# A gated recurrent attention layer in fp32 halves: the gates' projection whole ahead of attention, the layer norm two tiles earlier, and other orders at the seam and the end

**Trace summary.** How to read it: one execution, slowest core, us unless ns; L and a number is a source line. 1 busy time by engine, 2 the same in 40 slices (tenths; PEclk the granted TensorE clock), 3 DMA queues, 4 the chain that set the end, 5 groups by cost and what they waited for, 6 DMA issues and landing times.

```text
span 1844.0 us, 29973 instructions
## 1 busy us (share of the span) xinstructions
PE 1797.1 (97%) x8389; PEld 1476.6 (80%) x8389; DVE 1432.0 (78%) x2675; ACT 1250.0 (68%) x2425; POOL 1363.7 (74%) x1071
## 2 busy tenths in 40 slices
PE   7898999999999999999899999999999999999997
PEld 5677888888888888888788888888888888888874
DVE  4566888778787878778688888877787888777886
ACT  4655777677676767676576677677776777667664
POOL 3235878878787878787688978778787877778775
PEclk9989999999999999999999999999999999999999
DMA  8223222232322322222444313222231323222223
GB/s 261 103 81 98 63 81 77 62 81 79 81 79 62 86 54 100 56 86 80 137 133 129 122 55 89 80 75 70 72 90 47 91 68 91 68 78 70 73 87 114
DMA packets 88767, 161.68 MB, mean 88 GB/s; under 512 B 9616, under 2 KB 10976, under 8 KB 88704
## 3 DMA queue, kind: packets, MB, share of 16 engines
q1 hardware_dynamic: 87984, 159.16, 29.1%
q0 software_dynamic: 720, 1.77, 0.3%
HBM read 147.78 MB, written 13.11 MB: 87 GB/s over the span
## 4 chain that ended last, share of the span: by engine, by line
PE 92%; DVE 3%; issue 1%; ACT 1%; DMA 1%; POOL 1%; SPq 0%; DVEq 0%; ACTq 0%
PE pO L542 20%; PE pG L542 19%; PE pQ L542 19%; PE pK L542 10%; PE pY L542 10%; PE pS L542 5%; PE pC L542 5%; PE pZ L542 4%; DMA raw<-wstream 1%; PE pK L614 1%; PE pK L601 1%; DVE wl L1181 0%; DVE small L1398 0%; DVE xl L1181 0%; ACT sg L864 0%
## 5 line engine op out<-in xcount | busy, mean ns | idle before, releaser
L542 PE MATMUL pO<-wh,yq 128*128 128x512 f32 (+1 forms) x1029 | 347.3, 398 | 3.7 <-DVE sinT L1292 3.0
L1616 POOL TENSOR_TENSOR wl<-raw,wh 128x512 fp32r<-128x512 f32 x214 | 286.0, 1356 | 8.4 <-ACT wh L864 8.4
L1193 DVE SCALAR_TENSOR_TENSOR pS<-pS,scal,gb 128x128 f32<-128x128 f32 x512 | 145.1, 352 | 188.6 <-PE pS L542 144.9
L1601 POOL TENSOR_TENSOR yw<-yw,s 128x512 f32<-128x512 f32 x128 | 165.6, 1294 | 166.5 <-ACT yw L864 165.9
L1606 POOL TENSOR_TENSOR yq<-yw,yq 128x512 fp32r<-128x512 f32 x127 | 194.2, 1529 | 103.4 <-ACT yq L864 100.1
L542 PEld LDWEIGHTS pO<-wh,yq 128*128 128x128 f32 (+1 forms) x1029 | 194.7, 189 | 51.1 <-issue 5.3
L542 PE MATMUL pG<-xh,wh 128*128 128x512 f32 (+1 forms) x516 | 213.3, 413 | 0.0
L1587 POOL TENSOR_TENSOR q<-tq,tr 128x512 f32<-128x512 f32 x128 | 172.5, 1348 | 51.2 <-DVE tr L1235 51.1
L542 PE MATMUL pG<-xh,wl 128*128 128x512 f32 (+1 forms) x516 | 203.5, 394 | 0.0
L542 PE MATMUL pO<-wl,yq 128*128 128x512 f32 x512 | 203.1, 397 | 0.0
L1597 POOL TENSOR_TENSOR qe<-q,gb 128x512 f32<-128x512 f32 x128 | 198.5, 1551 | 4.6
(11 more groups left out here) (263 smaller groups left out, 4632.2 us busy)
## 6 DMA issues: line engine op xcount, KB each, us to landing
raw<-wstream SPq DMA_DIRECT2D x224, 256.0 KB, 5.3
gb<-decay_rows SPq DMA_DIRECT2D x128, 256.0 KB, 3.9
gb<-decay_exps SPq DMA_DIRECT2D x128, 256.0 KB, 4.9
acc<-x SPq DMA_DIRECT2D x16, 256.0 KB, 8.2
fg<-gate_layer SPq DMA_DIRECT2D x13, 256.0 KB, 5.2
fx<-x SPq DMA_DIRECT2D x13, 256.0 KB, 6.1
out<-fg SPq DMA_DIRECT2D x13, 256.0 KB, 2.0
x_hi<-xh SPq DMA_DIRECT2D x2, 1024.0 KB, 5.1
```

The source lines that it names most:

```text
L542: return nc.tensor.matmul(o, l, r, start=start, stop=stop)
L1193: last = stt(out=pS[:, c], in0=pS[:, c], scalar=scal_v[:, DT, s, h:h + 1], in1=dec[:, c], op0=ALU.mult, op1=ALU.mult)
L1601: tt(heads(yw[:, :]), heads(yw[:, :]), chunk_of(s_v, s), ALU.mult).then_inc(g_t, 1)
L1616: tt(slab(wl, k), part(raw, slot), slab(wh, k).bitcast(F32), ALU.subtract).then_inc(w_lo_done, 1)
```

**Old kernel.**

- measured, median of 3: 1843.67 us
- profiled execution: 1846.22 us, span 1844.0 us
- busy: PE, DVE, ACT, POOL: 1797.1, 1432.0, 1250.0, 1363.7 us
- share of the chain that ended last: PE, DVE: 92%, 3%
- PE busy in 0:200 us of the span: 174.54 us, granted clock 0.94
- PE busy in 200:900: 700.00 us, clock 1.00
- PE busy in 900:950: 44.60 us, clock 0.93
- PE busy in 950:1790: 839.27 us, clock 1.00
- PE busy in 1790:1844: 38.65 us, clock 0.92
- granted clock in 60:80, 80:100, 1828:1836, 1836:1844: 0.83, 0.95, 0.75, 0.71
- DVE's wait for the DMA `fx<-x` in 1780:1844: 1.8 us, once

**Computes.**

```python
xn = layernorm(x)                                    # x: 2 x 1024 x 512
q, k, v = rope(xn @ Wq.T), rope(xn @ Wk.T), xn @ Wv.T   # 32 heads of q, 8 of k and v, D = 128
dt = softplus(xn @ Win.T + dt_bias);  g = dt * -exp(A_log_bias)
G = cumsum(g within chunks of 128)
scores = q_c @ k_c.T;  decay = where(causal, exp(G_i - G_j), 0)
y_intra = (scores * decay) @ (v * dt)
cstates = (k_c * exp(G_last - G)).T @ (v * dt)       # scanned over chunks: state * exp(G_last) + cstates
y = y_intra + (q_c * exp(G)) @ state_before
y = y / sqrt(mean(y*y) + eps) * gnorm_w
gate = xn @ Wg.T
s = (y * gate * sigmoid(gate)) @ Wo.T
ffn = silu(xn @ kernel + bias + the LoRA terms picked by the gates)
out = x + s * ffn
```

**Modification.** Five things move; no arithmetic of the result changes.

- In every step the second half of the gates' projection (`gates_end`) comes ahead of attention and no longer behind it.
- In the first step of all, the keys' projection comes ahead of the chunk state.
- Ahead of the loop, statistics and normalisation run two tiles further ahead (`n + 2`), from round 1 on.
- Where the first batch ends, the two reloads of x are issued behind the weight slabs of their step. In the last group the reloads of the last four final tiles are issued together at step CU, with one pair of buffers more (`raw`, four slabs).
- The last output projection goes to its own bank (pQ) from y halves of its own (vsh, vsl), and the product and the sum of the last prepared tile are split and moved.

```diff
--- before.py
+++ after.py
@@ -236,10 +236,10 @@
         gb_in = [sem(f"gb_in{i}") for i in range(2)]
         x_out = [sem(f"x_out{i}") for i in range(2)]
         x_back = [sem(f"x_back{i}") for i in range(2)]
-        fin_in = [sem(f"fin_in{i}") for i in range(5)]
+        fin_in = [sem(f"fin_in{i}") for i in range(6)]
         cum_out = sem("cum_out")
         gl_out = [sem(f"gl_out{i}") for i in range(2)]
-        out_out = [sem(f"out_out{i}") for i in range(5)]
+        out_out = [sem(f"out_out{i}") for i in range(6)]
 
         pe_names = ("scores", "qproj", "oproj", "y", "kproj", "vproj", "cstate", "sumsq", "ktrans", "vtrans",
                     "gproj", "oproj_half")
@@ -285,9 +285,9 @@
 
             return WO + NEXT.index(k)
 
-        OWN = TILES - 3
+        OWN = TILES - 4
         LAST_SLAB = KERN + (BATCH * GROUPS - 1) * SLABS + QGKV + 3
-        own = [part(t, i) for t in (cosT, sinT, raw) for i in range(2)]
+        own = [part(t, i) for t in (cosT, sinT) for i in range(2)] + [part(raw, i) for i in range(RING)]
 
         def fin_slot(k):
 
@@ -432,21 +432,19 @@
                         tile_back(j, s)
                     elif end and s > 2 and not (last and s > CU):
                         tile_back(j, s - 1)
-                    if end and j + 1 < BATCH and s % CU == 0:
-                        sp.wait_ge(pe_g, after(T + s + CU - 1)); sp.wait_ge(pe_kp, after(G * 2 + s // CU))
-                        sp.wait_ge(pe_vp, after(G * 2 + s // CU))
-                        x_unit_back(s // CU)
-                    if last and s > CU:
-                        if s == CU + 1:
-                            for c_ in range(CH - 3, CH):
-                                tile_back(j, c_)
-                            tile_back(j, CU)
+                    if last and s == CU:
+                        for c_ in range(CU, CH):
+                            tile_back(j, c_)
                     if j > 0 and isinstance(g, int) and g == 0 and s == 0:
                         tile_back(j - 1, CH - 1)
                     ms = [m for _, m in (replaced(0, last) + o_late if s == 0 else []) + replaced(s + 1, last)]
                     for m in ms:
                         src = (m - WO) * P if m >= WO and end else (g * SLABS + QGKV + m) * P
                         slab_load(N + m, SLOT[m], BACK[m], wstream[bass.ds(src, P), :])
+                    if end and j + 1 < BATCH and s % CU == 0:
+                        sp.wait_ge(pe_g, after(T + s + CU - 1)); sp.wait_ge(pe_kp, after(G * 2 + s // CU))
+                        sp.wait_ge(pe_vp, after(G * 2 + s // CU))
+                        x_unit_back(s // CU)
                     if end and s > 1:
                         store(j, s - 2)
                     if j > 0 and isinstance(g, int) and g == 0 and s < 2:
@@ -529,7 +527,7 @@
                 sp.sem_inc(passed, 1)
                 sp.wait_ge(out_out[i], (OWN + 1 - i) // 2 * 16)
                 sp.sem_inc(passed, 1)
-            for i in range(2, 5):
+            for i in range(2, 6):
                 sp.wait_ge(out_out[i], 16)
                 sp.sem_inc(passed, 1)
 
@@ -640,16 +638,18 @@
                 mm(pZ[:, :], ones_r[:, :], sh[:, :], True, False)
                 mm(pZ[:, :], ones_r[:, :], sl[:, :], False, True).then_inc(pe_ss, 1)
 
-            def output(t, n):
+            def output(t, n, pO=pO, parts=None):
 
                 pe.wait_ge(a_yh, after(t)); pe.wait_ge(g_yl, after(t))
-                pe.wait_ge(v_acc, after(t - 1))
+                if parts is None:
+                    pe.wait_ge(v_acc, after(t - 1))
+                yh_, yl_ = parts or (yh, yl)
                 for h in range(R):
                     if n is not None:
                         pe.wait_ge(w_lo_done, after(n + h))
                     cols = slice(h * C, (h + 1) * C)
                     w = slice((QGKV + h) * 512, (QGKV + h + 1) * 512)
-                    last = mm3(pO[:, :], yh[:, cols], yl[:, cols], wh[:, w], wl[:, w], h == 0, h == R - 1)
+                    last = mm3(pO[:, :], yh_[:, cols], yl_[:, cols], wh[:, w], wl[:, w], h == 0, h == R - 1)
                     if h == 1:
                         last.then_inc(pe_oh, 1)
                 last.then_inc(pe_o, 1)
@@ -696,24 +696,24 @@
                         if late:
                             scores(t, s, u)
                         gates_begin(t + CU, h, usb, weights(2 * h + 1))
-                    if late:
+                    if ahead:
                         gates_end(h, usb)
                     attention(t, s, K + s, u, pY, (v_yg, after(t - 1)))
-                    if ahead and not late:
-                        gates_end(h, usb)
                     if not late:
                         output(t - 1, N if s == 1 else None)
                     if ahead and h == 3:
                         values_transpose(un)
+                    if late:
+                        keys(un, usb, weights(KEYS))
                     if s < KEPT:
                         chunk_state(K + s, s, u)
                     sum_squares(t)
-                    if ahead and h == 0:
+                    if ahead and h == 0 and not late:
                         keys(un, usb, weights(KEYS))
                     if ahead and h == 2:
                         values(un, usb, weights(VALUES))
                 if last:
-                    output(T + CH - 1, None)
+                    output(T + CH - 1, None, pQ, (vsh, vsl))
 
             def x_transpose(n):
 
@@ -942,6 +942,10 @@
                 act.wait_ge(v_yg, after(t))
                 act.wait_ge(pe_o, after(t - 1))
                 f(yh[:, :], yw[:, :], ACT.Copy).then_inc(a_yh, 1)
+
+            def last_y_hi(t):
+                act.wait_ge(v_yg, after(t)); act.wait_ge(pe_cs, after(ALL_STEPS // CH * KEPT - 1))
+                f(vsh[:, :], yw[:, :], ACT.Copy).then_inc(a_yh, 1)
 
             def sigmoid(pre, sig, sems, k, ready, free):
 
@@ -1034,7 +1038,7 @@
                         gate_sigmoid(t + CU)
                 if last:
                     rms(T + CH - 1)
-                    y_hi(T + CH - 1)
+                    last_y_hi(T + CH - 1)
 
             def tile_rstd(n):
                 act.wait_ge(ln_mv, after(n))
@@ -1110,9 +1114,9 @@
                 if r == TILES // 2 - 2:
                     rows_hi(r + 1)
                 coming = [n for n in (2 * r + 4, 2 * r + 5) if n < TILES]
-                if r > 1:
-                    for n in coming:
-                        tile_rstd(n)
+                for n in coming:
+                    if n + 2 < TILES:
+                        tile_rstd(n + 2)
                 tile_sigmoid(2 * r - 2)
                 tile_sigmoid(2 * r - 1)
                 for n in coming:
@@ -1295,22 +1299,26 @@
                 dve.wait_ge(a_y2, after(t)); dve.wait_ge(a_y2h, after(t))
                 minus(sl[:, :], pZ[:, :], sh[:, :]).then_inc(v_y2l, 1)
 
-            def prepared_tile(j, c):
+            def prepared_product(j, c):
 
                 k = j * CH + c
                 a = acc[:, c * 512:(c + 1) * 512]
                 dve.wait_ge(v_acc, after(ALL_STEPS - CH - 1)); dve.wait_ge(fin_in[fin_slot(k)], fin_loaded(k))
-                q, r = fin_tiles(k)
-                tt(a, a, q, ALU.mult).then_inc(fin_p, 1)
+                tt(a, a, fin_tiles(k)[0], ALU.mult).then_inc(fin_p, 1)
+
+            def prepared_sum(j, c):
+
+                k = j * CH + c
+                a = acc[:, c * 512:(c + 1) * 512]
                 dve.wait_ge(fin_p, 1)
-                tt(a, a, r, ALU.add).then_inc(fin_p, 1)
+                tt(a, a, fin_tiles(k)[1], ALU.add).then_inc(fin_p, 1)
 
             def last_tile(j, c):
 
                 k = j * CH + c
                 q = fin_tiles(k)[0]
                 dve.wait_ge(pe_o, after(ALL_STEPS - 1)); dve.wait_ge(fin_p, 2)
-                tt(q, pO[:, :], q, ALU.mult).then_inc(fin_p, 1)
+                tt(q, pQ[:, :], q, ALU.mult).then_inc(fin_p, 1)
                 dve.wait_ge(fin_p, 3)
                 tt(q, q, acc[:, c * 512:(c + 1) * 512], ALU.add).then_inc(fin_a, 1)
 
@@ -1384,11 +1392,12 @@
                     elif not (first and s == 0) and not (last and s == CU):
                         accumulate(t - 1, (s - 1) % CH, begin and s > 0)
                 if last:
-                    prepared_tile(j, CH - 1)
                     gated(T + CH - 1, y_bank(CH - 1, last))
+                    prepared_product(j, CH - 1)
                     dve.wait_ge(a_yh, after(T + CH - 1))
-                    minus(yl[:, :], yw[:, :], yh[:, :]).then_inc(g_yl, 1)
+                    minus(vsl[:, :], yw[:, :], vsh[:, :]).then_inc(g_yl, 1)
                     finished(j, CH - 2)
+                    prepared_sum(j, CH - 1)
 
             nc.vector.memset(eps_ln, LN_EPS)
             nc.vector.memset(eps_rms, RMS_EPS).then_inc(p0_const, 1)
@@ -1488,11 +1497,11 @@
                 if r == TILES // 2 - 2:
                     rows_lo(r + 1)
```

(10 more changed lines are left out.)

**Estimate beforehand.** TensorE was taken to bound the kernel, so only the two ends and the seam could give time: 7 + 2.5 + 5 + 3.0 + 1.5 = 19 us off 1843.7, giving 1825 us, 1816 to 1835 in 8 cases of 10.

**Outcome.** New time over old: 0.9962, so close to no change.

The kernel with all five changes takes 1837.45 us, median of 6 runs (1836.15 to 1838.03), against 1843.66 us in the 6 runs of before that go with them (1842.11 to 1847.24). The ratio is 0.9962, 95% interval 0.995 to 0.9974: about 7 us less, where 19 were forecast, and outside the range of 1816 to 1835 us. The profiled execution has 1836.62 us beside its span of 1834.4 us.

The account below looks back on a forecast made before the run.

Parts of the forecast that it names:

- The moved half costs nothing: Steady loop: attention and squares come 1.4 us later, about 1.0 us of slack stays, so no wait: 0.
- strongest way to end slower: Loop steps with little slack lose 0.3 us each to late ScalarE squares: 38 us, ending at 1863; slower 0.04.
- Ahead of the loop, 9.5 us forecast: Before the loop: 7 us from normalised-tile waits and clock; first step: 2.5 us from keys filling the weighted-values wait.
- At the seam, 5 us forecast: Between the batches: slabs ahead of x's reloads remove the 5.4 us wait for low scores, gaining 5 us.
- At the end, 4.5 us forecast: Kernel's end: 3.0 us from the last output's own bank and y tile, 1.5 us from earlier final-tile loads.

**Why the forecast of 1825 us was too low, and what the change did.**

**Main cause.** The full change takes 1837.45 us, only 7 us less than before, because putting the gates' projection whole ahead of attention costs 8 us of the 14 to 15 us that the rest of it gives. With the half put back behind attention in all chunks the kernel took 1829.23 us. With it put back only in the last chunk of each group of eight it took 1826.95 us. The cost is made in that one chunk. There attention now comes 1.4 us later, and ScalarE stands idle for it for 4.01 us and no longer 2.65. The square of y begins 1.4 us later, and what ScalarE, VectorE and GpSimd do in order behind it (the gate and its sigmoid, the norm, the gated y, its halves) still 0.85 us later against TensorE's next scores. The output of the next chunk needs the low half of y, and had 0.4 us of room left: the half was done 6.49 us behind the scores, and the output began at 6.86. Now the half is done at 7.32 and the output begins at 7.43, 0.6 us late. In all 15 gaps it begins 0.10 to 0.11 us behind the half, also in the one gap of 1.04 us where the others have 0.42. TensorE had no idle time in the loop to take this up. A first chunk gets 0.65 us longer at 14 boundaries and 1.31 us at the one between the batches, 10.4 us in all. Against this the third chunk of the second batch gets 1.0 us shorter, as attention's wait of 0.7 us there (near 1040 us before) is gone, and the other chunks get up to 0.04 us shorter each, 1.8 us in all. Between the scores matmuls at 201.74 and 1795.35 us of the kernel before the changed one (195.53 to 1788.86) gains only 0.3 us, where the seam between the batches alone gave 7.9: the loop itself lost 7.6.

**"The moved half costs nothing": wrong, and this step decided the outcome.** The forecast measured the room of one consumer, the sum of squares, 2.45 us ahead of TensorE's read, took off 1.4 us and stopped there. That room was real: TensorE waits nowhere in the steady loop for the low squares. But the square is not the end of the line. The same late start runs through ScalarE's program into the next chunk, and the shortest room stood there, at the output. In the kernel before it was 0.4 us in the first chunk of a group, whose attention has no product with the state and lasts only 0.7 us, 1.7 us in the fifth chunk, and 2.2 us or more in the others. In the fifth chunk it is 0.3 us in the full change, which is still enough. What was 1.4 us behind attention was a cushion for y as well as work. The forecast did name late work of ScalarE as its strongest way to end slower, at 0.3 us in each of 128 steps. The trace has it in 15 steps, at 0.65 us in most of them.

**Ahead of the loop, 9.5 us forecast: too large.** The forecast counted 7 us for the waits for normalised tiles and the clock behind them, and 2.5 us for the wait for the weighted values. The waits for normalised tiles went, all but the first and 0.9 us on the second. In their place TensorE waits 4.8 us for the low LoRA rows and 1.2 for the low half of x. Where the keys' projection now fills the wait for the weighted values (2.5 us), attention then waits 1.3 us for the low scores. The traces have the early chunks of the loop 6.2 us earlier (the same scores matmul at 201.74 us before and at 195.53). Some 2.3 us of this belong to the one execution that was profiled before: with only the seam changed, code that leaves this part alone, that matmul came at 199.44 us, and the profiled run of before had 1846.22 us against a median of 1843.67. So this term is near 3.9 us. The first scores matmul of the loop came at 160.14 us with only the seam changed and at 158.40 in the full change: 1.7 us, for the 7 forecast. From it to the matmul at 195.53 it is 37.1 us in place of 39.3: 2.2 us, for the 2.5 forecast. The 7 were read as if a wait that is taken away could not be followed by the next one.

**At the seam, 5 us forecast: right in mechanism, too small.** With the reloads of x moved behind the slabs and nothing else, the kernel took 1835.55 us against 1843.46, 7.9 us less. The forecast counted the 5.4 us wait, from 913.93 to 919.33 us, and left out what lay behind it. The granted clock was 0.81 in the stretch 916 to 918, 0.50 from 918 to 924 and 0.98 from 924 to 926; it is 1.00 there once TensorE has no pause. So TensorE ran the first 4.7 us behind the pause at the lower of its two levels, 1.2 GHz in place of 2.4. At half speed that is a loss of about 2.4 us, an estimate from these rows, and with the pause 7.8. By the Trainium skill (TensorE: Matmul & The Clock Gate, What's actually happening) the gate has these two levels and follows how busy TensorE has been. The trace agrees: the clock fell from 1.00 to 0.50 inside the pause, came back under steady work, and without the pause it did not fall. The cause of the pause was that the slabs were queued behind 2 MB of x: the first took 11.38 us to land, where the median is 5.3, and putting them ahead of the two reloads took the pause away. By the Trainium skill (DMA: Bandwidth & Descriptors, Queues, rings and completion order) each DMA engine takes the descriptors of one ring in order; the trace agrees: the reloads, issued at 899.43 and 900.07 us, landed at 907.6 and 911.5, and the slab, issued at 900.74, at 912.1. Issued ahead of them it took 6.2 us.

**At the end, 4.5 us forecast: right where the projection is half behind.** From the scores at 1795.35 us (before), 1788.86 (full change) and 1782.27 (half behind) to the end of the span it is 48.7, 45.5 and 43.8 us. So the other changes give 4.8 us; of these the whole projection takes 1.7, with TensorE's wait for the low scores at 3.8 us and no longer 2.8. The last output no longer waits 3.0 us for the tile before; a wait of 0.5 us for y's low half stands in its place, or of 2.0 us with the projection half behind. VectorE's wait of 1.8 us for the load of x is gone, and from the last output's first matmul to the end it is 6.9 us (1827.50 to 1834.4) in place of 8.4 (1835.65 to 1844.0), the 1.5 us forecast. These are single executions: with the same code in this part, two others ended 0.7 us later than before (seam alone) and 1.0 us later than the full change (half behind in the last chunks alone).

**The sum by these terms:** 3.9 + 7.9 + 3.1 - 7.6 = 7.3 us gained, against 6.2 between the medians and 7.0 by the ratio. The forecast's 19 us of gains had two more errors that cancel in part (ahead of the loop 6 too many, at the seam 3 too few); without the projection's 8 us the kernel lands at 1829 us, inside the range.

**What stays open.** How the few hundredths of a microsecond in the other chunks arise wasn't tried, nor why the boundary between the batches loses 1.31 us where the others lose 0.65; its room before was 0.4 us as at the others. The layer norm's part and the keys' part ahead of the loop were not run apart, and the run of the projection alone (1848.39 us, only 3.8 us slower than before) shows that these prices don't simply add: there the projection filled 2 us of the seam's wait, and the granted clock stayed 1.00 behind the 3.3 us that were left.

**What to carry to other kernels.**

Work of the busiest engine that stands between two dependent steps is also the time in which the other engines catch up. Before it is moved, follow the late result through every in-order engine to all its readers, into the next iteration and for each kind of iteration (first, last, without state), and compare with the smallest room found, not with that of the nearest reader. Where a wait appears, look one step upstream of it before putting things back: with the projection half behind again in the chunk that waits the kernel took 1839.25 us, no less than the full change, and with it half behind in the chunk ahead of that one 1826.95 us, 10.5 us less.

And a pause of TensorE is worth more than its length where the clock falls behind it: 5.4 us of pause were worth 7.9. A pause of 3.3 us at the same place, in the kernel with the projection alone moved, left the granted clock at 1.00.

**What the hardware showed that was not expected.**

A tile subtraction of 128x512 on GpSimd took 1.30 us in one order and 1.61 us in another that began it 0.3 us earlier (6.02 us behind the scores matmul in the full change, 5.72 with the gated y first), and so ended no earlier. Which accesses of the other engines stretched it was not isolated.
